# Parameter rows turned on TensorE, split scale chains, centred W2, and the last two groups finished row by row

**Profile.** One profiled execution on the slowest core, in us unless ns is written; L12 is line 12 of the kernel. 1 busy time (PEld: TensorE's weight loads), 2 busy tenths in 40 slices (PEclk: granted clock), 3 DMA queues, 4 the chain that ended last, 5 costly groups with the idle time before them and its releaser, 6 DMA issues.

```text
span 257.2 us, 4385 instructions
## 1 busy us (share of the span) xinstructions
PE 196.2 (76%) x1368; PEld 124.5 (48%) x1368; DVE 215.3 (84%) x563; ACT 137.8 (54%) x335; POOL 156.2 (61%) x174
## 2 busy tenths in 40 slices
PE   0215524998997977999699998799999799995520
...
DVE  2634989579979896989899899999978999988755
...
GB/s 159 206 321 233 6 0 0 8 102 1 5 96 0 1 105 4 3 16 95 0 0 30 80 0 3 33 77 3 0 210 196 1 53 94 34 94 41 1 83 82
...
## 3 DMA queue, kind: packets, MB, share of 16 engines
...
q10 hardware_dynamic: 3572, 1.08, 1.8%
...
HBM read 11.17 MB, written 4.46 MB: 61 GB/s over the span
## 4 chain that ended last, share of the span: by engine, by line
PE 36%; DVE 25%; DMA 11%; issue 9%; ACT 8%; ACTq 5%; SPq 3%; POOL 2%; DVEq 0%
PE hP L1182 11%; DMA mask<-onehots 8%; PE simP L1163 8%; ACTq L648 4%; DMA onehots<-ohT 3%; SPq L514 3%; PE yP L1224 3%; PE yP L1223 3%; PE yP L1222 3%; DVE smax L937 2%; DVE hm L1005 2%; DVE z L1021 2%; PE shortP L1198 2%; PE shortP L1139 2%; DVE out_sb L1057 2%
## 5 line engine op out<-in xcount | busy, mean ns | idle before, releaser
L1163 PE MATMUL simP<-uT 128*128 128x512 f16 (+3 forms) x288 | 56.8, 332 | 0.7 <-DVE smax L937 0.7
L606 POOL TENSOR_TENSOR hl<-hm,hh 128x512 f16<-128x512 f32 x32 | 39.1, 1222 | 25.5 <-ACT hh L744 25.5
L1182 PE MATMUL hP<-xmT,w1h 128*128 128x512 f16 x160 | 41.9, 385 | 5.8 <-issue 2.5
L1163 PEld LDWEIGHTS simP<-uT 128*128 128x128 f16 x288 | 25.9, 99 | 20.1 <-issue 2.9
L1224 PE MATMUL yP<-w2l,hh 128*128 128x256 f16 x128 | 35.5, 277 | 0.0
L1223 PE MATMUL yP<-w2h,hl 128*128 128x256 f16 x128 | 35.5, 277 | 0.0
L1222 PE MATMUL yP<-w2h,hh 128*128 128x256 f16 x128 | 35.5, 277 | 0.0
L749 ACT ACTIVATE z<-z,zb,zr 128x256 f32<-128x256 f32 x32 | 17.7, 593 | 25.2 <-DVE zb L1041 25.2
L595 POOL TENSOR_TENSOR xmT<-mixt,xmT 128x512 f16<-128x512 f32 x16 | 21.4, 1339 | 12.0 <-ACT xmT L715 11.8
L1131 PE MATMUL shortP<-ident,xn_st 128*128 128x128 f32 x64 | 14.0, 316 | 17.2 <-DVE xn_st L897 16.7
L937 DVE TENSOR_REDUCE smax<-simP 128x1 f32<-128x512 f32 (+3 forms) x48 | 26.1, 544 | 1.0 <-PE simP L1163 1.0
(11 more groups left out here) (156 smaller groups left out, 443.7 us busy)
## 6 DMA issues: line engine op xcount, KB each, us to landing
...
```

The source lines that it names most:

```text
L606: nc.gpsimd.tensor_tensor(hl[:, g, q - 1], hm[:, m % 4], hh[:, g, q - 1], ALU.subtract).then_inc(lo_done, 1)
L1163: last = mm(bank[:, 0:w], u[:, i * KD + k, t * P:(t + 1) * P], u[:, j * KD + k, lo * P:hi * P], start=(n == 0), stop=(n == len(terms) - 1))
L1182: last = mm(hP[H % 2][:, :], (w1h, w1l)[i][:, k, cols], xmT[:, b % 2, j * KD + k, g * GW:(g + 1) * GW], start=(n == 0), stop=(n == len(ter ...
```

**Timings so far.**

| what | value |
|---|---|
| median of 3 runs | 259.86 us (258.84 to 260.31) |
| the profiled execution, and its span | 259.12 us, 257.2 us |
| TensorE busy (PE) | 196.2 us, 76% |
| VectorE busy (DVE) | 215.3 us, 84% |
| ScalarE busy (ACT) | 137.8 us, 54% |
| GpSimd busy (POOL) | 156.2 us, 61% |
| mean granted TensorE clock | 0.973 |

**Task.**

```
xn = layernorm(x)                       # x is (4, 1024, 256) f32, eps 1e-5
out = gelu(xn);  u = out / norm(out)
seq_sim = max over s < t of u[t].u[s];  ema_sim = u . ema/norm(ema)
gate = 1 - alpha + alpha*exp(-tau*(w*seq_sim + (1-w)*ema_sim))
xm = k0*xn[t-1] + k1*xn[t] + k2*xn[t+1]
h = xm @ W1[p] + b1[p];  path = h @ W2[p] + b2[p]     # 9 paths, 256 -> 64 -> 256
p* = argmax(tanh(xm @ Wo1 + bo1) @ Wo2 + bo2)
ffn = layernorm(xn + path[p*]) * gamma + beta
result = x + out*gate + ffn
```

**Change tried.**

- The mixing taps, the ema vector, b1 and bo1 are loaded as 14 rows of 128 and turned by one TensorE transpose; before they were loaded column by column. ScalarE issues fewer loads, SyncE more; W1 is loaded ahead of the last two tiles of batch 0.
- W1's scale chain and W2's are separate, on TensorE with banks of their own. W1's low half, the ema and gate constants and batch 0's unit scaling run on GpSimd, and ema's square on ScalarE.
- W2 and b2 are centred over their columns, so that the mean of z is known from x alone (`zmean`); the variance is a sum of squares taken by ScalarE (`z_square`), and `z_stats` with its aggregation is gone from VectorE.
- The first batch is normalised in three spans (2, 3, 3 tiles), before in two halves.
- In groups 6 and 7 each row is finished alone: VectorE multiplies by gamma and closes the row, GpSimd adds beta to the gated output, and each row has a store.
- The order tables are replaced by one table of turns (`TURNS`) that places each step of each engine.

```diff
+        BY_ROW = NG * B - 2
+
+        def z_span(G, i):
+
+            return slice(i, i + 1) if G >= BY_ROW else slice(0, GT) if i == GT - 1 else None
...
-        small_loads = [
-            (kmix[:, :, k], mix_k[:, k * P:(k + 1) * P].rearrange("j p -> p j")) for k in range(KD)
-        ] + [
+        row_loads = [
+            (rows[0:6, :], mix_k.rearrange("j (k p) -> (j k) p", p=P)),
+            (rows[6:8, :], ema.rearrange("(k p) -> k p", p=P)),
+            (rows[8:12, :], b1[0:2 * NJ, :].rearrange("(j a) m -> j (a m)", a=2)),
+            (rows[12:13, 0:M], b1[E - 1:E, :]),
+            (rows[13:14, M:2 * M], bo1.rearrange("(o m) -> o m", o=1)),
+        ]
+        knob_loads = [
             (knobs[:, 0:1], log_tau.partition_broadcast(P)),
             (knobs[:, 1:2], log_blend.partition_broadcast(P)),
             (knobs[:, 2:3], logit_seq.partition_broadcast(P)),
...
         w2_loads = [
-            (b1s[:, 0:NJ], b1[0:2 * NJ, :].rearrange("(j a) m -> (a m) j", a=2)),
-            (b1s[0:M, NJ:NJ + 1], b1[E - 1:E, :].rearrange("o m -> m o")),
             (w2s[:, 0:NJ, :], W2[0:2 * NJ].rearrange("(j a) m d -> (a m) j d", a=2)),
             (w2s[0:M, NJ, :], W2[E - 1]),
             (w2s[M:2 * M, NJ, :], W2[E - 1]),
             (b2s[M:M + E, :], b2),
             (b2s[M + PAD:M + PAD + E, :], b2),
-            (bo1s[M:2 * M, :], bo1.rearrange("(m o) -> m o", o=1)),
+        ]
+        router_loads = [
             (wo2s[M:2 * M, :], Wo2),
             (bo2r[:, :], bo2.partition_broadcast(P)),
+        ]
+        affine_loads = [
...
             for i in range(NT // 2):
+                if i == NT // 2 - 1:
+                    for dst, src in w1_loads:
+                        sp.dma_start(dst, src).then_inc(w1_loaded, 16)
...
+            def w1_low_b():
+                pool.wait_ge(w1_split, 2)
+                nc.gpsimd.tensor_scalar(w1s[:, :, 0:EM - M], w1s[:, :, 0:EM - M], sc[:, 3:4], None,
+                                        ALU.mult).then_inc(w1_whole, 1)
+                pool.wait_ge(w1_whole, 2)
+                nc.gpsimd.tensor_tensor(w1l[:, :, 0:EM - M], w1s[:, :, 0:EM - M], w1h[:, :, 0:EM - M],
+                                        ALU.subtract).then_inc(w1_ready, 1)
...
+            def unit(n, t):
+                if n == 0:
+                    if t % GT == 0:
+                        pool.wait_ge(rn_ready, half_no(n, t // GT))
+                    pool.wait_ge(gelu_done, t + 1)
+                    need(pool, tu_done, t - 3)
+                    nc.gpsimd.tensor_scalar(unit_st[:, t % 4], out_sb[:, n, t], rnorm[:, n % 2, t:t + 1], None,
+                                            ALU.mult).then_inc(unit0_ready, 1)
...
+            def z_invert(G, i):
+                g, t = G % NG, z_span(G, i)
+                if t:
+                    pool.wait_ge(zve_ready, z_no(G, i))
+                    nc.gpsimd.tensor_tensor(zr[:, g, t], zve[:, g, t], mhalf[:, t], ALU.pow).then_inc(zr_ready, 1)
...
+                if G >= BY_ROW:
+                    pool.wait_ge(gated, Y + 1)
+                    nc.gpsimd.tensor_tensor(out_sb[:, b, t], out_sb[:, b, t], bet[:, :], ALU.add).then_inc(beta_in, 1)
...
-            for dst, src in small_loads:
-                act.dma_start(dst, src, allow_slow_non_contiguous=True).then_inc(small_loaded, 16)
             act.wait_ge(padded, 1)
+            for dst, src in row_loads:
+                act.dma_start(dst, src).then_inc(rows_loaded, 16)
+            for dst, src in knob_loads:
+                act.dma_start(dst, src).then_inc(knobs_loaded, 16)
             for dst, src in w2_loads:
-                act.dma_start(dst, src, allow_slow_non_contiguous=True).then_inc(w2_loaded, 16)
-
-            def w1_high():
-                act.wait_ge(scales_ready, 1)
+                act.dma_start(dst, src).then_inc(w2_loaded, 16)
+            act.wait_ge(blank, 1)
+            nc.scalar.activation(junk[:, 0, 0:1], mhalf[:, 0:1], ACT.Gelu_apprx_tanh)
...
+            def w2_mean():
+                act.wait_ge(w2_loaded, 16 * len(w2_loads))
+                for j in range(NJ + 2):
+                    row = w2s[:, j, :] if j <= NJ else b2s[:, :]
+                    if j >= 2:
+                        act.wait_ge(w2_means, j - 1)
+                    nc.scalar.activation(wide[:, j % 2], row, ACT.Copy, scale=-1.0 / D,
+                                         accum_out=nmean[:, j:j + 1]).then_inc(w2_means, 1)
 
             def w2_high():
                 act.wait_ge(scales_ready, 1)
-                nc.scalar.activation(w2h[:, :, :], w2s[:, :, :], ACT.Copy, scale=sc[:, 10:11])
-                nc.scalar.activation(b2h[:, :], b2s[:, :], ACT.Copy, scale=sc[:, 12:13])
-
-                nc.scalar.activation(w2s[:, :, :], w2s[:, :, :], ACT.Copy, scale=sc[:, 10:11])
-                nc.scalar.activation(b2s[:, :], b2s[:, :], ACT.Copy, scale=sc[:, 12:13]).then_inc(w2_split, 1)
+                for j in range(NJ + 1):
+                    nc.scalar.activation(w2s[:, j, :], w2s[:, j, :], ACT.Identity, bias=nmean[:, j:j + 1],
+                                         scale=sc[:, 10:11])
+                nc.scalar.activation(b2s[:, :], b2s[:, :], ACT.Identity, bias=nmean[:, NJ + 1:NJ + 2],
+                                     scale=sc[:, 12:13]).then_inc(w2_centred, 1)
+                act.wait_ge(w2_centred, 1)
+                nc.scalar.copy(w2h[:, :, :], w2s[:, :, :])
+                nc.scalar.copy(b2h[:, :], b2s[:, :]).then_inc(w2_split, 1)
...
+            def z_square(G, i):
+                b, g = divmod(G, NG)
+                Y = GT * G + i
+                t = g * GT + i
+                act.wait_ge(z_done, Y + 1)
+                if G >= NG and i == 0:
+                    act.wait_ge(zve_ready, z_no(G - NG, GT - 1))
+                need(act, zss_ready, Y - 1)
+                nc.scalar.activation(wide[:, Y % 2], z[:, g, i], ACT.Square, bias=zmean[:, b, t:t + 1],
+                                     accum_out=zss[:, g, i:i + 1]).then_inc(zss_ready, 1)
+
             def affine(G, i):
                 g = G % NG
+                if G >= BY_ROW:
+                    return
...
+            def w1_max():
+                dve.wait_ge(rows_kept, 1)
+                nc.vector.tensor_reduce(amax[:, 3:4], b1s, AX.X, ALU.max, apply_absolute_value=True)
                 dve.wait_ge(w1_loaded, 16 * len(w1_loads))
-                nc.vector.tensor_reduce(amax[:, 1:2], w1s[:, :, 0:EM], AX.XY, ALU.max, apply_absolute_value=True)
                 nc.vector.tensor_reduce(amax[:, 2:3], w1s[:, :, EM:EM + M], AX.XY, ALU.max, apply_absolute_value=True)
-                dve.wait_ge(w2_loaded, 16 * len(w2_loads))
-                nc.vector.tensor_reduce(amax[:, 3:4], w2s[:, :, :], AX.XY, ALU.max, apply_absolute_value=True)
-                nc.vector.tensor_reduce(amax[:, 4:5], b1s[:, :], AX.X, ALU.max, apply_absolute_value=True)
-                nc.vector.tensor_reduce(amax[:, 5:6], b2s[:, :], AX.X, ALU.max,
-                                        apply_absolute_value=True).then_inc(amax_ready, 1)
-
-            def w_top():
-                dve.wait_ge(w_turned, 1)
-                link(nc.vector.reduce_max(tops[0:5, 1:2], yP[0:5, 0:P], AX.X))
-                ts(spread[0:5, :], ident[0:5, 0:5], tops[0:5, 1:2], None, ALU.mult).then_inc(w_topped, 1)
-
-            def w_scale():
-
-
-                dve.wait_ge(w_shown, 1)
+                nc.vector.tensor_reduce(amax[:, 1:2], w1s[:, :, 0:EM], AX.XY, ALU.max,
+                                        apply_absolute_value=True).then_inc(w1_amax, 1)
...
+                ts(zmean[:, b], nbias[:, b], sc[:, 12:13], None, ALU.mult)
...
-            def z_stats(G, i):
-                dve.wait_ge(z_done, GT * G + i + 1)
-                need(dve, zmv_ready, G - 1)
-                nc.vector.bn_stats(zst[:, G % NG, i], z[:, G % NG, i]).then_inc(zst_ready, 1)
-
-            def z_var(G):
-                g = G % NG
-                dve.wait_ge(zst_ready, GT * G + GT)
-                for i in range(GT):
-                    last = nc.vector.bn_aggr(zmv[:, g, i], zst[:, g, i])
-                last.then_inc(zmv_ready, 1)
-                dve.wait_ge(zmv_ready, G + 1)
-                ts(zve[:, g], zmv[:, g, :, 1], sc[:, 13:14], None, ALU.add).then_inc(zve_ready, 1)
...
+            def z_var(G, i):
+                g, t = G % NG, z_span(G, i)
+                if not t:
+                    return
+                dve.wait_ge(zss_ready, GT * G + t.stop)
+                ts(zve[:, g, t], zss[:, g, t], 1.0 / D, sc[:, 13:14], ALU.mult, ALU.add).then_inc(zve_ready, 1)
...
+                if G >= BY_ROW:
+                    b, g = divmod(G, NG)
+                    t = g * GT + i
+                    dve.wait_ge(z_done, GT * G + i + 1)
+                    dve.wait_ge(tu_done, NT * B)
+                    if G > BY_ROW:
+                        dve.wait_ge(result_ready, done_no(G - 1, i))
```

(187 more changed lines are left out.)

325 lines of the change are left out of this document (203 added, 122 removed).

**Effect.** The edit saved 5.1% of the run time.

The changed kernel took 246.61 us (245.43 to 246.87) against 259.62 us for the kernel before: a ratio of 0.949, 95% interval 0.945 to 0.953, or 13.0 us less. In some executions of every kernel the trace shows a lower granted clock and the time is some per cent longer; the ratios and intervals compare the other executions alone. The changed kernel's profiled span is 244.6 us, 12.6 us under the 257.2 us of before.

What follows compares the result with a forecast made beforehand. It took ScalarE's loads to bound the head, TensorE and VectorE in turn the middle, and the last four rows' waits the end. Terms of 5 + 5 + 5 = 15 us from 259.9 gave 244.9, say 245 us, range 237 to 252 us.

Steps and rivals of the forecast that it cites:

- Head: Up to the first similarity and expert products: fewer ScalarE loads, early Gelu table, unit scalings on GpSimd, separate W1 chain; 5 us.
- an earlier Gelu: Head: ScalarE issues 13 loads in place of 19 and touches its Gelu table early; 4 to 6 us.
- GpSimd's share: Head: the eight unit scalings go to GpSimd; no size of its own within the 5 us.
- W1's own scale chain: Head: W1's chain no longer waits for W2; no size of its own within the 5 us.
- Middle: Long middle: VectorE loses 16.8 us of statistics and aggregations, ScalarE takes 32 squares; 5 us gained.
- The cap: Middle: TensorE has only 3.5 us idle per 50, some 12 us over 170 us, limiting the gain to 5 us.
- End: Last residual to end of span: a row's shorter closing chain takes near 6.5 us in place of 11.5 us; 5 us.
- The strongest rival: GpSimd delays first router product 5 us, new order makes TensorE wait 5 us in the middle: 265 us; slower given 0.03.

Runs made afterwards that it cites:

- run 132: Not a run label but a count: by 110 us TensorE had run 132 similarity matmuls with the change and 90 before.

**Why the prediction was right, and where its steps were not.**

**The outcome.** 245 us was forecast, within 237 to 252 us, and 246.6 us measured. The main cause: the new operations and the new order gain together, and neither does alone. Two mixtures show it. Of the time of the kernel before, the new operations in the old order took 1.009, the new order with most of the old operations 1.017, and both new 0.949. From the first residual to the end of the span the kernel before took 182.0 us, these two mixtures 178.7 and 179.2 us, and the changed kernel 168.9 us: 3.3 and 2.8 us alone, 13.1 us together (the 178.7 us is of the slowest of six executions, 1.1 us above their median). Up to the first residual both mixtures lost more than 8 us (83.6 and 83.7 us for 75.2 us), and both had some steps placed by hand, so that they are slower than the kernel before may be owed to those places. Inside the new order the operations that could be taken back are worth 1.017 - 0.949 = 6.8%, about 18 us. W1's low half on GpSimd, the turned parameter rows, the centred W2 and the three spans of batch 0 were never taken back singly, so what each of them gives or costs stays open.

**Where the gain lies.** TensorE's idle time fell by 5.2 us up to 60 us, by 4.0 us from 60 to 210 us and by 5.3 us behind 210 us, 14.5 us in all, while its busy time rose by 1.9 us; the difference is the 12.6 us by which the span is shorter. Some of the 5.2 us is no gain, since TensorE's clock was at half from 38 to 51 us and the same matmuls counted longer. The end got shorter with less work left for it: behind 210 us TensorE had 22.9 us of work and 12 similarity matmuls, in the kernel before 30.2 us and 55.

**Head, 5 us forecast for an earlier Gelu, GpSimd's share and W1's own scale chain, felt at the first similarity and expert products.** The place was wrong, and the size holds by one measure only. (The trace has the table load at 15.51 us and the first Gelu at 16.81 us; the forecast took the first for the second.) The first Gelu came 5.9 us earlier (16.8 to 10.9 us) and the first router product 17.7 us earlier (42.7 to 25.0 us), but the first residual behind an expert product did not move (75.2 to 75.7 us). From 20 to 50 us GpSimd was busy 9.83, 9.23 and 9.68 us of 10: W1's low half took it 2.88 and 2.12 us for its large part, where VectorE had needed 1.42 us, and the batch's unit scalings took 0.9 us each:

```profile
24.25 2.88 POOL L700 TENSOR_SCALAR w1s<-w1s,sc 128x1024 f32<-128x1024 f32 x1
27.21 2.12 POOL L703 TENSOR_TENSOR w1l<-w1s,w1h 128x1024 f16<-128x1024 f32 x1
```

The Trainium skill, GPSIMD Engine Reference, section 3.1 Elementwise, has a two-input operation of GpSimd at about twice VectorE's time; the traces agree roughly (adding beta to 128x256 takes GpSimd 0.86 us in the mean at the end of the changed kernel, VectorE 0.41 us before). The lead went into similarity products instead: by 110 us TensorE had run 132 similarity matmuls with the change and 90 before, and 78 of the router's and hidden products for 96. That work paid back only behind the 24th of the 32 residuals. With the loads and the table touch put back and W1 waiting again for W2's scales, the kernel took 255.2 us, 8 us more, and the first residual came at 84.6 us. So the head's items are worth 8 us inside the new order, 5.2 us by TensorE's idle time up to 60 us, and nothing at the first residual, since the new order spent the early start on work that the old order did later. The table load itself is 1.28 us in both traces, begun at 15.51 us before and at 8.70 us after, ahead of the data. The Trainium skill, ScalarE: Activation LUTs, section What ACT_TABLE_LOAD costs, puts it at 1283 ns, and the trace agrees.

**Middle, 5 us forecast from 16.8 us of statistics taken off VectorE, capped by TensorE's idle time.** That the statistics held the kernel back was right, the size low, and the 16.8 us was not what VectorE was spared. With the statistics back on VectorE the kernel took 255.3 us, a ratio of 0.976 for 0.949, about 7 us (4.7 to 9.4 us by the intervals); first to last residual went from 160.3 to 167.3 us. But VectorE's busy time rose by only 10.3 us with them, and with the change it had fallen by 1.4 us: the same normalisation took 0.68 us in place of 0.51 us each (5.1 us more in all), the second and third mixing tap 5.7 us more together, and gamma and the closing operations of the last eight rows, new in this form, 10.5 us. Why the same operations took longer is not shown. The cap was sound for the stretch it was read from: between 60 and 210 us TensorE's idle time fell from 12.3 to 8.3 us and no further. What it missed is the stretch behind 210 us: with the statistics back the 24th residual came 2.8 us later (212.7 for 209.9 us), the last one 5.9 us later. And none of the 10.2 us gained between the first and the last residual shows before the 24th. ScalarE took the squares without becoming the limit (104.8 us busy of 150).

**End, 6.5 us forecast from the last residual to the end, in place of 11.5 us.** It took 8.6 us, so this term was 2.8 us and not 5. The step that failed added up the durations of one row's chain and took the engines for free. The gate of the last batch comes only at 228.4 us; behind it GpSimd does eight beta sums of 0.72 to 0.99 us and eight powers of single columns of about 0.73 us, VectorE the gated and closing sums, and from 230 to 240 us GpSimd is busy 10.00 and VectorE 9.83 us of 10. The last row's square is done at 237.1 us and its power starts at 241.20 us. Still, finishing the two groups in fours again took 251.6 us, about 4 us more by the ratios: the stretch behind the last residual grew by 2.6 us and the last residual came 2.9 us later. So part of the gain that the forecast put behind the last residual lay in front of it.

**The strongest rival** was that GpSimd's new work holds back the first router product and the new order makes TensorE wait. In the changed kernel the first half did not occur: the router product came 17.7 us earlier. With the new operations in the old order it did, as the router product came at 49.2 us for 42.7 us before and the first residual at 83.6 us. The second half did not occur either: with the new order TensorE's idle time from 60 to 210 us fell, and without it the new operations gained nothing as a whole.

**How much of the hit was luck.** The forecast treated the order as a risk and gave it no term, though the gain does not come without it. Taken back one at a time in the new order, head, statistics and end are worth 8, 7 and 4 us, 19 us and not 15 us, while the kernel gained 13 us. So the sum came near partly because errors cancel: head and middle were sized too small, the end too large, and what the rest of the change costs, some 6 us by this account, was left out.
